# A written-out opening for a chunked attention kernel: weight norms by TensorE, and matmuls on a zeroed buffer

## The edit

The weights' norms no longer go through GpSimd. For each matrix alone, TensorE transposes the column of row sums, VectorE takes the maximum of that row, and TensorE spreads it over the partitions by a matmul with a row of ones. The square root is replaced by halving the exponent with a shift. The first two steps (s = -1 and 0) are no longer made by the steady body: each engine has an opening of its own, written out operation by operation, in which the squares, transposes and halves of single column groups stand between operations of the first chunks. TensorE also runs 28 matmuls of 512 columns on the zeroed buffer SS, 18, 6 and 4 at a time, into the bank AV2[:, 1], ahead of the first projection. Transposed groups rotate through three banks behind the first two. The helper for waits is renamed throughout, which is left out here.

```diff
 def run(eng, body):
-    for s in range(-1, 4):
+    for s in range(1, 4):
         body(Step(0, s))
...
-W_BANKS = PJ + (SC + [AV2[:, i] for i in range(2)]) * 3 + SC
-W_REUSE = len(PJ + SC) + 2
+NORMS = AV2[:, 0]
+spare = [SC[0], SC[1], AV2[:, 1]]
+W_BANKS = PJ + [spare[k % 3] for k in range(4 * GROUPS - 2)]
+W_REUSE = len(PJ + spare)
...
 # GpSimd
-def norms(pair):
-    at = slice(2 * pair, 2 * pair + 2)
-    pool.wait_ge(norm2_done, pair + 1)
-    g.partition_all_reduce(norm2_all[:, at], norm2[:, at], P, RMAX).then_inc(norm2_reduced, 1)
-    pool.wait_ge(norm2_reduced, pair + 1)
-    g.tensor_tensor(norm[:, at], norm2_all[:, at], half4[:, at], ALU.pow).then_inc(norm_done, 1)
...
 # VectorE
+def top_norm(j):
+    dve.wait_ge(norm_turned, j + 1)
+    v.tensor_reduce(norm_max[:, j:j + 1], NORMS[0:1, j * P:(j + 1) * P], mybir.AxisListType.X, ALU.max).then_inc(norm_max_done, 1)
+
+def scale_w(j):
+    m = W_ORDER[j]
+    at = slice(m, m + 1)
+    dve.wait_ge(norm_spread, j + 1)
+    link(v.tensor_scalar(pow2[:, at].bitcast(U32), NORMS[:, j * P:j * P + 1].bitcast(U32), 1, EXP_BITS,
+                         ALU.logical_shift_right, ALU.bitwise_and))
+    link(v.reciprocal(rpow2[:, at], pow2[:, at]))
+    v.tensor_scalar(w_scale[:, at], rpow2[:, at], TOP / HALF_EXP, None, ALU.mult).then_inc(w_scaled, 1)
+    dve.wait_ge(w_scaled, j + 1)
...
 # TensorE
-w_transposes(0, 2 * GROUPS)
+def keep_busy(n):
+    for i in range(n):
+        t_.matmul(AV2[:, 1], filler[:, 0:P], filler[:, 0:E], start=True, stop=True)
+
+def turn_norm(j):
+    m = W_ORDER[j]
+    pe.wait_ge(norm2_done, j + 1)
+    t_.transpose(NORMS[0:1, j * P:(j + 1) * P], norm2[:, m:m + 1], ident[:]).then_inc(norm_turned, 1)
+
+def spread_norm(j):
+    pe.wait_ge(norm_max_done, j + 1)
+    t_.matmul(NORMS[:, j * P:j * P + 1], ones_row[:], norm_max[:, j:j + 1], start=True, stop=True).then_inc(norm_spread, 1)
+
+def opening():
+    first, second = ops(Step(0, -1)), ops(Step(0, 0))
+    pe.wait_ge(zeroed, 1)
+    keep_busy(18)
+    w_turn(0, 0)
+    w_turn(0, 1)
+    keep_busy(6)
+    turn_norm(0)
+    spread_norm(0)
+    w_turn(0, 2)
+    w_turn(0, 3)
+    keep_busy(4)
+    turn_norm(1)
+    spread_norm(1)
+    w_turn(1, 0)
+    w_turn(1, 1)
+    w_turn(1, 2)
+    first.project_k(0)
...
```

More of the change, by code:

```diff
@@ L52, in __init__, with upto @@
         self.sem, self.per, self.by, self.base = sem, per, by, base
+    def upto(self, i, k=0):
+        return self.sem, self.at(i, k)
     def at(self, i, k=0):
         return i * (self.per * self.by) + (self.base + self.by * (k + 1))
[L58 to L62, removed]
 def build(nc, x, Wq, Wk, Wv, Wo, attn_bo, ln_g, ln_b, out):
@@ L339, in body @@
                 now.turn_k(0)
-            first = ops(Step(0, -2))
-            first.turn_x(0)
-            first.turn_x(1)
+            def opening():
+                early, first, second = ops(Step(0, -2)), ops(Step(0, -1)), ops(Step(0, 0))
+                early.turn_x(0)
+                early.turn_x(1)
+                first.turn_q(0)
+                first.turn_k(0)
+                first.turn_x(0)
+                first.turn_q(1)
+                first.turn_x(1)
+                first.turn_k(1)
+                second.turn_k(0)
+            opening()
             run(sp, body)
@@ L442, in cut @@
                         k = b * GROUPS + hg
-                        wait(pool, sc_copied, s, k // 2)
+                        pool.wait_ge(*sc_copied.upto(s, k // 2))
                         stand(pool, "pool")
@@ L458, in spread_k @@
                             return
-                        wait(pool, k_hi, n, b)
+                        pool.wait_ge(*k_hi.upto(n, b))
                         stand(pool, "pool")
@@ L466, in spread_q @@
                             return
-                        wait(pool, q_hi, n, b)
+                        pool.wait_ge(*q_hi.upto(n, b))
                         stand(pool, "pool")
@@ L504, in body, with opening @@
                 prev.split_s(1)
[L506 to L510, removed]
+            def opening():
+                early, first, second = ops(Step(0, -2)), ops(Step(0, -1)), ops(Step(0, 0))
+                early.rstd0_of_x()
+                early.rstd1_of_x1()
+                first.x1_bias()
+                first.rstd0_of_x()
+                first.rstd1_of_x1()
+                first.spread_k(0)
+                first.spread_q(0)
+                first.spread_q(1)
+                first.spread_k(1)
+                second.x1_bias()
+                second.rstd0_of_x()
+                second.split_a(0, 0)
+                second.cut(0, 1)
+                second.split_a(0, 1)
+                second.split_a(0, 2)
+                second.cut(0, 3)
+                second.split_a(0, 3)
+                second.spread_k(0)
+                second.cut(1, 1)
+                second.split_a(1, 0)
+            opening()
             run(pool, body)
@@ L542, in next_x @@
                             return
-                        wait(act, x_gained, f, 1)
+                        act.wait_ge(*x_gained.upto(f, 1))
                         stand(act, "act")
@@ L550, in store_y @@
                             return
-                        wait(act, y_done, back, 1)
+                        act.wait_ge(*y_done.upto(back, 1))
                         stand(act, "act")
@@ L557, in front_scale @@
                             return
-                        wait(act, rstd0_done, f)
-                        if PROJECT:
-                            wait(act, x_lo, n, b)
+                        act.wait_ge(*rstd0_done.upto(f))
+                        if not PROJECT:
+                            act.wait_ge(gain_scaled, 1)
+                        else:
+                            act.wait_ge(*x_lo.upto(n, b))
                         a.activation(TP[b][:], gain[:], ACT.Identity, bias=1.0, scale=rstd0[:, b:b + 1]).then_inc(g0_done.sem, 1)
@@ L594, in exp_relu_k @@
                             return
-                        wait(act, k_filled, n, b)
-                        if ATTEND:
-                            wait(act, k_lo, s, b)
+                        act.wait_ge(*k_filled.upto(n, b))
+                        if not ATTEND:
+                            act.wait_ge(scales_done, 1)
+                        else:
+                            act.wait_ge(*k_lo.upto(s, b))
                         a.activation(PHI[:, b], PJ[b], ACT.Exp, scale=inv_scale[:, 1:2]).then_inc(k_exp.sem, 1)
@@ L604, in exp_relu_q @@
                             return
-                        wait(act, q_filled, n, b)
-                        if ATTEND:
-                            wait(act, q_phi, s, b)
+                        act.wait_ge(*q_filled.upto(n, b))
+                        if not ATTEND:
+                            act.wait_ge(scales_done, 2)
+                        else:
+                            act.wait_ge(*q_phi.upto(s, b))
                         a.activation(PHI[:, 2 + b], PJ[b], ACT.Exp, scale=inv_scale[:, 0:1]).then_inc(q_exp.sem, 1)
@@ L728, in body @@
                 now.exp_relu_k(1)
-                if opening:
-                    w_half(2)
                 now.split_a(1, 0)
                 now.exp_relu_q(0)
[L734 to L744, removed]
-            first.x_half(0)
@@ L746, in _, with opening @@
-            first.x_half(1)
-            square(3)
-            w_half(1)
+            def opening():
+                early, first, second = ops(Step(0, -2)), ops(Step(0, -1)), ops(Step(0, 0))
+                early.front_scale(0)
+                early.front_scale(1)
+                square(0, 0)
+                early.next_x()
+                square(0, 1)
+                square(0, 2)
+                square(0, 3)
+                square(1, 0)
+                square(1, 1)
+                early.normalise(0)
+                square(1, 2)
+                square(1, 3)
+                early.x_half(0)
+                w_half(0, 0)
+                w_half(0, 1)
+                w_half(0, 2)
+                w_half(0, 3)
+                early.normalise(1)
+                square(2, 0)
+                square(2, 1)
+                early.x_half(1)
+                square(2, 2)
+                square(2, 3)
+                w_half(1, 0)
+                w_half(1, 1)
+                w_half(1, 2)
+                first.front_scale(0)
+                first.front_scale(1)
+                w_half(1, 3)
+                first.exp_relu_k(0)
+                square(3, 0)
+                square(3, 1)
+                square(3, 2)
+                square(3, 3)
+                first.exp_relu_k(1)
+                w_half(2, 0)
+                first.k_half(0)
+                w_half(2, 1)
+                first.k_half(1)
+                first.exp_relu_q(0)
+                w_half(2, 2)
+                w_half(2, 3)
+                first.q_half(0)
+                first.normalise(0)
+                first.x_half(0)
+                first.exp_relu_q(1)
```

(197 more changed lines are left out.)

360 lines of the change are left out of this document (171 added, 189 removed).

## The computation

```python
x = x + 0.5 * ffn(layernorm(x))
x = x + attention(layernorm(x))        # causal linear attention, 16 heads of 32
x = x + 0.5 * ffn(layernorm(x))

# ffn as the kernel computes it: only its outer layer norm is left
ffn(h) = layernorm(h) * ln_g + ln_b
# attention
q, k, v = h @ Wq.T, h @ Wk.T, h @ Wv.T
pq, pk = elu(q) + 1, elu(k) + 1
S += outer(pk_t, v_t); z += pk_t       # for each position t
out_t = (pq_t @ S) / (pq_t . z + 1e-5)
return out @ Wo.T + bo
```

## Baseline

| | before |
|---|---|
| time, median of 3 runs | 969.82 us (969.0 to 972.33) |
| profiled execution | 969.87 us, span 968.1 us |
| TensorE matmul busy | 898.7 us (93%) |
| VectorE busy | 825.5 us (85%) |
| ScalarE busy | 759.3 us (78%) |
| GpSimd busy | 713.2 us (74%) |

### Profiler output for the unedited kernel

The page is one execution under the profiler, slowest core; times in us unless marked ns, Lnnn a source line. Parts: engine busy times, 40 slices in busy tenths (PEclk is TensorE's granted clock), DMA queues, the critical chain, the costliest instruction groups (busy, mean ns, idle before and its releaser), DMA issues. The chain is left out here.

```text
span 968.1 us, 29903 instructions
## 1 busy us (share of the span) xinstructions
PE 898.7 (93%) x10240; PEld 524.6 (54%) x10240; DVE 825.5 (85%) x1513; ACT 759.3 (78%) x1327; POOL 713.2 (74%) x879
## 2 busy tenths in 40 slices
PE   1368999999999999999999999999999999999974
PEld 1134555565555556655555556555555566555541
DVE  3376899998999999999999999999999999988763
ACT  4457888887888888888888888888888888878761
POOL 1036778777977777788877877788777777888761
PEclk8589999999999999999999999999999999999996
DMA  7136688787666877676767776776678776777772
GB/s 261 31 66 122 121 174 156 159 141 144 150 147 150 173 152 161 141 150 147 153 145 163 164 161 147 139 155 147 150 150 173 152 160 142 149 125 128 130 129 65
DMA packets 421404, 139.80 MB, mean 144 GB/s; under 512 B 402544, under 2 KB 402544, under 8 KB 421360
## 3 DMA queue, kind: packets, MB, share of 16 engines
q1 hardware_dynamic: 404496, 106.73, 59.4%
q10 hardware_dynamic: 16864, 32.51, 10.2%
HBM read 21.76 MB, written 16.78 MB: 40 GB/s over the span
## 5 line engine op out<-in xcount | busy, mean ns | idle before, releaser
L1125 PE MATMUL PJ<-wT,XT 128*128 128x512 f16 x2304 | 530.0, 382 | 15.4 <-DMA XT<-XH 7.6
L1125 PEld LDWEIGHTS PJ<-wT,XT 128*128 128x128 f16 x2304 | 217.7, 98 | 264.4 <-issue 18.0
L454 POOL TENSOR_TENSOR A<-AM,A 128x512 f16<-128x512 f32 x256 | 292.4, 1162 | 33.0 <-ACT A L649 33.0
L1224 PE MATMUL PJ<-wT,AT 128*128 128x512 f16 x768 | 178.5, 382 | 1.7 <-DMA AT<-ATTN 1.5
L446 POOL TENSOR_SCALAR_AFFINE_SELECT AM<-AM 128x512 f32<-128x512 f32 x128 | 81.8, 639 | 117.7 <-ACT AM L639 117.5
L649 ACT ACTIVATE A<-AM 128x512 f16<-128x512 f32 x256 | 153.9, 630 | 10.6 <-POOL AM L446 10.5
L1195 PE MATMUL AV<-SS,QS 128*128 128x33 f16 x1024 | 112.2, 178 | 5.4 <-POOL A L454 4.4
L1198 PE MATMUL AV<-VN,A 128*128 128x33 f16 x3072 | 116.9, 178 | 0.0
L1224 PEld LDWEIGHTS PJ<-wT,AT 128*128 128x128 f16 x768 | 71.7, 98 | 80.1 <-DMA AT<-ATTN 2.8
L1198 PEld LDWEIGHTS AV<-VN,A 128*128 128x128 f16 x3072 | 109.3, 96 | 3.7
L891 DVE TENSOR_TENSOR AM<-SC,causal 128x512 f32<-128x512 f32 x128 | 87.6, 684 | 22.9 <-PE SC L1175 22.7
(11 more groups left out here) (98 smaller groups left out, 1522.9 us busy)
## 6 DMA issues: line engine op xcount, KB each, us to landing
out_dram<-Y ACTq DMA_DIRECT2D x32, 512.0 KB, 3.1
X<-in_L_attn_x_dram ACTq DMA_DIRECT2D x30, 512.0 KB, 3.5
X<-in_L_attn_x_dram SPq DMA_DIRECT2D x2, 512.0 KB, 7.2
A<-in_L_attn_Wk_dram SPq DMA_DIRECT2D x1, 1024.0 KB, 9.4
A<-in_L_attn_Wq_dram SPq DMA_DIRECT2D x1, 1024.0 KB, 11.7
QS<-in_L_attn_Wv_dram SPq DMA_DIRECT2D x1, 1024.0 KB, 13.8
QS<-in_L_attn_Wo_dram SPq DMA_DIRECT2D x1, 1024.0 KB, 15.8
XT<-XH SPq DMA_TRANSPOSE x64, 3.5
```

The lines of the kernel that those rows point to most:

```text
L454: g.tensor_tensor(A[:, b, LO, hg], AM[:, k % 4], A[:, b, HI, hg], ALU.subtract).then_inc(a_lo.sem, 1)
L1125: ins = t_.matmul(PJ[b], XT[:, w, c, b * C:(b + 1) * C], wT[m_][:, m, c, :], start=(c, w, m) == todo[0], stop=(c, w, m) == todo[-1])
L1224: ins = t_.matmul(PJ[b], AT[:, b, w, c * C:(c + 1) * C], wT[3][:, m, c, :], start=(c, w, m) == todo[0], stop=(c, w, m) == todo[-1])
```

## Forecast, written ahead of the run

TensorE was taken to bound the steady state, with the opening ahead of it waiting on the weight norms. Norms 11 to 12 us, the rest from order, 20 us off by the work check: 950 us, 943 to 957 in 8 of 10.

## Timing with the edit

Change in run time: -2.9%.

The changed kernel takes 942.13 us (median of 4 runs, 941.33 to 944.25) beside 970.42 us for the kernel before (median of 4, 969.0 to 972.33). The ratio is 0.9711, with a 95% interval of 0.9686 to 0.9735: 28 us faster, where 20 were forecast and 27 were the most that the range held.

A forecast was written before the change was run, and what follows sets the result against it.

The forecast's parts named there:

- Some 11 to 12 us for the norms: Opening: replacing both GpSimd norm steps by transpose, row maximum and one-column matmul, about 1.5 us each, saves 11 to 12 us.
- TensorE sets the pace afterwards: Steady state: TensorE is busy 439.35 of 440 us, so starting it earlier shortens the end nearly whole.
- About 1 us for the fillers: Opening: filler matmuls lift TensorE's clock, but the projections they speed up are followed by waits; given 1 us.
- the term for the order: Opening: interleaving squares, halves and projections per matrix shrinks stalls and gives the rest of the gain beyond the norms.
- The check by work: 20 to 80 us: VectorE's 34.3 us packed at 85% take 40 us and not 60, so 20 us go; at 70%, 11.
- near 28: Opening: the first projection, at 42.07 us before, should start near 28 us.
- near 54: Opening: the first scores, at 74.17 us before, should start near 54 us.
- The strongest way to slower: Opening: five engines' written-out orders wait for one another at the norms, with 28 matmuls in the way; 975 us, slower 0.04.

## Afterwards

### Why the prediction was right in direction and 8 us short

The main cause is as forecast: the two round trips of the weight norms through GpSimd's all-reduce were what the opening waited for. Putting them back into the changed kernel, a pair of matrices at a time, made it 965.06 us, which takes back 23 of the 28 us; putting TensorE's round trip into the kernel before, in its old order, gave 956.99 us, 11.9 less than 968.88. The 23 are the most that the trips can be worth there, since in that run the first matrix also waited 3.8 us for the second's squares and the first all-reduce started 3.0 us after its input. The first trip took 8.4 us and now takes 1.1, and VectorE's waits for GpSimd's power, 8.40 and 5.27 us, are gone.

Point by point:

- Some 11 to 12 us for the norms, at an estimated 1.5 us a trip: right in size, in part by luck. In the old order they gave 11.9 us, perhaps up to 3 more, since TensorE stood 2.79 us for the second pair's spread ahead of the first projection in that run. But the two trips took 2.25 and 4.57 us there and not 1.5, which is 9.9 us less than the 8.40 and 8.35 before; the first row sums also started 1.8 us earlier, because the shift and the first weight landed earlier, and the forecast had no term for that. In the changed kernel the third and fourth matrix's trips are as long as GpSimd's were, 7.8 and 8.2 us; there VectorE has other work to do and idles 1.4 us.
- TensorE sets the pace afterwards, so an earlier steady state comes off the end whole: right. The step after the first scores comes 28.5 us earlier, and the span is 28.5 us shorter.
- About 1 us for the fillers (the matmuls on the zeroed buffer): within the noise. Without them the kernel took 942.07 us beside 942.13, and the first scores started 0.26 us earlier. Their effect on the clock is seen (eight transposes in 1.04 us and not in 1.94), but it was spent in a wait: TensorE idled 2.08 us for the first norm a little later, and turned it at 14.99 us, beside 15.06 without fillers.
- The step that failed is the term for the order, the rest of the 20 us forecast, about 8 us. With TensorE's norms in place, the order is worth 14.9 us (956.99 less the 942.07 of the changed kernel without fillers, as neither has them), or up to some 3 us less by that wait. The check by work that was to back the sum packed VectorE's 34.3 us of 20 to 80 us at 85% and left the start at 20 us. The share came out, 34.5 us in the 40 us from 20 to 60, 86%; but it was picked between 70% and the steady 91%, and the work in it is partly other work, so this is luck. What the check left out is that the work ahead of 20 us moves too: VectorE had done 5.62 us of work by then and now has done 11.24. At 86%, the 5.62 us more are worth some 6.5 us, by estimate. And it stopped at 80 us, where VectorE then did 13.13 us in 20, against 17.40 in the stretch that now follows.
- The lead ahead of 20 us has two parts in the change that the forecast didn't price, besides the loads that land earlier. ScalarE makes the first front's gains ahead of the squares: with the squares first again the kernel took 949.59 us, 7.5 more, since VectorE stood 8.81 us at the front and reached the first row sums at 21.36 and not at 14.59 us. And the two constants are waited for apart: with both waited for at the start it took 944.48 us, 2.4 more, which is close to the noise (a run of the changed kernel took 944.25). With this lead the first projection came at 24.12 us and not near 28, and the first scores at 49.97 and not near 54. The rest of what the order is worth wasn't taken apart.
- The forecast stopped counting at the first scores. From there to the next step's q projection the stretch fell from 40.3 to 36.0 us, another 4.3. The old order of that step, put back on three engines, cost nothing (942.01 us). What the two traces show there is TensorE waiting 3.58 us for the turned x before, and 1.3 us in two waits after, and 24 k matmuls in 7.04 us before, where two lots of 12 take 2.76 each after. VectorE writes the last half of that x at 77.81 us before, 3.6 us after the first scores start, and at 47.27 us after, 2.7 us ahead of them. That fits, but it wasn't tried by a run of its own.

The strongest way to slower that the forecast named, engines waiting for each other at every norm, isn't seen: TensorE's waits at the norms' two crossings are 2.8 us in all up to 80 us.

The two changes aren't additive: the order alone, with the all-reduces and the matrices in pairs, is worth 3.8 us, the norms alone 11.9, both together 28. A likely reason, from the waits above, is that an order that has the sums ready sooner gains little while the next thing is a wait of 8 us, and the other way round.

### What to carry to other kernels

In an opening, follow what the first operation of the bottleneck hangs on back to time zero, and price each thing that moves on that chain, also ahead of the stretch in which the waits are seen. Where in-order engines feed each other, an operation that is ready early can still stand behind another one's wait: here row sums, ready before, stood behind a front that waited for ScalarE. A small reduction over partitions in such a chain can be made by a transpose, a row maximum and a matmul of ones, which took 1.1 us here where the all-reduce on GpSimd and its power took 8.4.

### What the runs showed of the hardware

GpSimd's all-reduce has a short record, 0.37 us, but the next GpSimd operation starts 6.65 to 7.13 us after its end, and nothing in the profile stands in between: its cost is read from the operation behind it.

With the norms back on GpSimd in the new order, the first all-reduce started 5.67 us after the operation before it and 3.0 us after its input, with no record in between; the second started 0.14 us after its input. In the kernel before, whose first all-reduce followed a wait of 10.35 us, the start came 0.14 us after the input both times. The Trainium skill's GPSIMD Engine Reference, section Instruction dispatch, says that the first call to a freshly loaded kernel pays about 6 us of code loading without an instruction in the profile. A load that began when the operation before had ended would fit the 5.67 us, but only 3.0 of them lie behind the input; no run here shows the load itself or when it begins.

The first loads land later in the kernels with the all-reduce. The lines give the first weight and the shift, with the time from issue to landing last; the first two are of the kernel before, the others of the changed one.

```profile
A<-in_L_attn_Wk_dram SPq DMA_DIRECT2D x1, 1024.0 KB, 9.4
shift<-in_L_ffn_ln_b_dram SPq DMA_DIRECT2D x1, 256.0 KB, 7.2
...
A<-in_L_attn_Wk_dram SPq DMA_DIRECT2D x1, 1024.0 KB, 7.6
shift<-in_L_ffn_ln_b_dram SPq DMA_DIRECT2D x1, 256.0 KB, 5.0
```

All eight kernels issue these loads within 0.01 us of the same times. In the other one with the all-reduce they take 9.3 and 7.1 us, and in the six without it 7.6 to 8.0 and 4.6 to 5.4. That is one trace of each, and what delays the loads isn't shown.

The clock of TensorE depended on what it had done before. In the kernel before, eight transposes behind 21.09 us of idle time took 1.94 us at a granted clock of 0.50, the lower of its two levels (1.2 GHz), and eight behind the first projection 1.04 us at 1.00, the upper (2.4 GHz). By these durations the first eight ran at the lower level without fillers (1.94 us) and at the upper behind 18 of them (1.04 us); the column of the granted clock reads 1.00 at both places. After the idle 2.08 us that followed in the changed kernel, the next eight took 1.70 us and the granted clock was 0.6 over them; after 2.09 us in the run with the second step in the old order, they took 1.09. So the clock that a pause of this length leaves differed between the two. The Trainium skill's TensorE: Matmul & The Clock Gate, section What's actually happening, says that the default state is throttled and activity releases it, which the 1.94 and 1.04 us agree with. What the fillers lacked was not an effect but a place where it counted: the norm behind them was turned only 0.07 us earlier.
